# A block of attention and feed-forward on eight cores: another place for the residual sum, another order of attention's work, and smaller transfers

## The chip, the cores and the metric

The kernel runs on the 8 cores of one Trainium2 chip, and each core runs the same program on its own rows. A core has five engines that run side by side and wait for each other through semaphores: TensorE (PE in the profile), VectorE (DVE), ScalarE (ACT), GpSimd (POOL) and SyncE (SP), which issues the transfers. The metric is the time on the device of the slowest core, in microseconds (us).

## The reference

One transformer layer on x of shape 2 x 1024 x 512, in float32: a normed attention with 16 query heads and 4 key heads of 32 columns, rotary positions and a causal mask, then a normed feed-forward part whose weights are 4-bit codes with a scale for every 32 of them. Both are added to their input.

```python
x = x + attn(layernorm(x), wq, wk, wv, wo)
x = x + ffn(layernorm(x), gate_W, gate_s, up_W, up_s, down_W, down_s)

def attn(x, wq, wk, wv, wo):
    q, k, v = rope(x @ wq), rope(x @ wk), x @ wv
    a = where(future, -inf, q @ k.T / sqrt(32))
    return softmax(a) @ v @ wo

def ffn(x, gate_W, gate_s, up_W, up_s, down_W, down_s):
    Wg, Wu, Wd = (dequant(w, s) for w, s in ...)       # 4096 x 512, 4096 x 512, 512 x 4096
    return (gelu(x @ Wg.T) * (x @ Wu.T)) @ Wd.T
```

## The kernel before

Four cores share one of the two sequences. A core owns every fourth row of it, 256 rows in two tiles of 128, and computes the keys and values of all 1024 rows, eight tiles, itself. No data passes between cores.

All engines follow instruction lists written out by hand. The table `AT` gives a slot number from 0 to 70 to every piece of work of the norms, the projections and attention. Each engine goes through the slots in order, and in each slot through the kinds of work in the order of its code (`phase_a`, then `phase_b`). So the table sets nothing but the order on each engine; the waits on semaphores do the rest.

Products are made from split numbers: a float32 value goes into a high part, rounded to the format of TensorE's fast mode, and a low part, the difference. The high part is a copy on ScalarE, the low part a subtraction on VectorE or GpSimd. A product is three passes: high by high, low by high, high by low (`split_product`).

The start: SP issues one queue of loads (line 486): the first key tile, `w_kv` (512 KB) in one transfer, three key tiles, the rope table, `w_q` (1 MB) in one transfer, four more key tiles, the mask, codes and scales. A key tile goes through statistics (`stats`, VectorE), the inverse deviation (`deviation`, GpSimd), the norm (`xn`, ScalarE), a transposition (`xt`, TensorE), the split (`xt_hi` on ScalarE, `xt_lo` on VectorE) and the projection. The projections come in the order of four key tiles, a query tile, four key tiles, a query tile; the query tile's projection waits for all four low parts of `w_q` (`w_q_lo`, VectorE). While it has nothing else, TensorE runs warming products whose results nobody reads (`keep_warm`, line 1016).

Attention: for eight units (a row tile and a key head), TensorE makes scores twice, by query for the row maxima (`piece`) and by key for the probabilities (`key`), then the products with the values (`pv`). ScalarE does the exponentials, GpSimd clips at the diagonal.

The end of attention is named c: the results of a row tile are transposed (`c_at`), split (`c_at_hi` on ScalarE, `c_at_lo` on VectorE) and multiplied by wo (`c_proj`). Then come the residual sum `c_x` and its moments (VectorE, line 961), written into PSUM, epsilon and the inverse deviation on GpSimd (`c_deviation`), and the norm in three parts on VectorE (`c_xn`, line 967): the whole first tile, and two halves of the second (`C_NORM`). The parts are transposed (`c_xt`), split (`c_xt_hi`, `c_xt_lo`, lines 759 and 971) and feed the feed-forward part. ScalarE copies the residual sum from PSUM to SBUF (`c_kept`, line 756).

The feed-forward part has 16 groups. A group's three weight parts, gate, up and down, are unpacked and scaled on VectorE (`full_weights`), their high part is copied on ScalarE (`weight_high`) and their low part made on GpSimd (`weight_low`, line 588). Five parts are made ahead, during attention (`EARLY`, the kinds `w_full`, `w_high`, `w_low`). For the others GpSimd waits at the end of its list of slots:

```python
pool.wait_ge(c_xt_lo, len(C_NORM))
for i in range(GROUPS):
    if i > 0:
        weight_low(i, 2)
```

ScalarE has the same wait ahead of its own loop, then scales, a packing of codes and a square, and only then the high part for which GpSimd waits. At the very end VectorE adds the residual sum to each row tile's result, and SP stores the tile.

## Time and profile before

| What | Value |
|---|---|
| runs shown, 3 | 238.39, 255.89, 255.99 us, median 255.89 |
| the profiled execution | 238.91 us |
| its span, from the first instruction to the last, slowest core | 237.2 us (235.8 to 237.2 over the cores) |
| busy share of the span: PE, DVE, ACT, POOL | 97%, 78%, 69%, 76% |
| bytes read from HBM, mean rate | 22.74 MB, 98 GB/s |
| chain of work that ended last: POOL, PE, issue, DVE | 29%, 29%, 28%, 6% |

The span is measured on the slowest core; the time of an execution is longer by what lies around the span. A busy share is a mean over stages with different limits, so the rows below are taken from single stages. A matmul's end is modelled, and consecutive matmuls overlap, so "busy" for PE means that something was in it.

### The profile page before, as it was taken

The numbers are of one execution on the slowest core, as the hardware profiler recorded it, in microseconds if no ns is written. First come the engines' busy times: TensorE is split into PE (matmuls) and PEld (weight loads), VectorE is DVE, ScalarE is ACT, GpSimd is POOL, SyncE is SP. The second block draws the span as 40 slices with busy tenths as digits, with TensorE's granted clock in tenths as the row PEclk, the third lists the DMA queues.
The fourth block names the chain that finished last, engine by engine and source line by source line (L and its number), as shares of the span: only waits on it lengthen the run. The fifth ranks groups of instructions, "written<-read, shape, count | busy, mean of one in ns | idle before, by whom it ended". The sixth has DMA issues, their size and how long they took to land.

```text
span 237.2 us, 4600 instructions; the slowest of 8 cores (235.8 to 237.2 us)
## 1 busy us (share of the span) xinstructions
PE 230.1 (97%) x1605; PEld 193.7 (82%) x1605; DVE 185.8 (78%) x351; ACT 164.7 (69%) x253; POOL 180.5 (76%) x195
## 2 busy tenths in 40 slices
PE   7999799999999999999999999999999999999994
PEld 2479699776766657699999999998999999999983
DVE  1498899998956374899999999999999999773332
ACT  2595897887677855488778877887797786663230
POOL 6326992735546665539999999999999999999830
DMA  6997973100000022055254225522441310000002
GB/s 127 288 302 233 274 276 114 66 0 3 0 3 1 3 85 93 0 133 174 82 148 177 87 93 180 180 63 115 180 177 34 146 44 0 4 0 0 3 0 88
DMA packets 7206, 23.56 MB, mean 99 GB/s; under 512 B 784, under 2 KB 912, under 8 KB 6928
## 3 DMA queue, kind: packets, MB, share of 16 engines
q1 hardware_dynamic: 7184, 23.27, 30.4%
q8 instruction: 13, 0.21, 0.4%
q14 instruction: 9, 0.07, 0.1%
HBM read 22.74 MB, written 0.52 MB: 98 GB/s over the span
## 4 chain that ended last, share of the span: by engine, by line
POOL 29%; PE 29%; issue 28%; DVE 6%; DMA 3%; ACT 2%; POOLq 1%; SPq 0%; ACTq 0%
POOL gu_lo L592 13%; PE psum L1152 8%; POOL act_lo L652 7%; POOL dn_lo L592 6%; PE psum L1035 5%; PE psum L1126 5%; PE psum L1108 4%; DMA x_keys<-in_x_keys 3%; PE psum L1097 1%; DVE w_lo L811 1%; PE psum L1246 1%; PE psum L1019 1%; DVE lhs_lo L836 1%; POOL rstd L552 1%; POOL k_nat L580 1%
## 5 line engine op out<-in xcount | busy, mean ns | idle before, releaser
L592 POOL TENSOR_TENSOR gu_lo<-w,gu_hi 128x1024 fp32r<-128x1024 f32 x32 | 76.6, 2414 | 5.1 <-ACT gu_hi L725 5.1
L1035 PE MATMUL psum<-q_stacks,gu_hi 128*128 128x256 f32 x512 | 69.0, 277 | 0.1
L1035 PEld LDWEIGHTS psum<-q_stacks,gu_hi 128*128 128x128 f32 x512 | 64.3, 188 | 1.8 <-ACT q_stacks L759 0.5
L725 ACT ACTIVATE gu_hi<-w 128x1024 fp32r<-128x1024 f32 x32 | 33.8, 1056 | 12.1 <-DVE w L929 11.4
L1035 PE MATMUL psum<-q_stacks,gu_lo 128*128 128x256 f32 x256 | 39.6, 277 | 0.0
L592 POOL TENSOR_TENSOR dn_lo<-w,dn_hi 128x1024 fp32r<-128x1024 f32 x16 | 38.5, 2408 | 0.8 <-ACT dn_hi L725 0.8
L929 DVE TENSOR_TENSOR w<-values,psum 128x1024 f32<-128x1024 fp8e5 x28 | 33.9, 1212 | 2.4 <-POOL gu_lo L592 1.1
L1035 PEld LDWEIGHTS psum<-q_stacks,gu_lo 128*128 128x128 f32 x256 | 33.9, 188 | 0.0
L740 ACT ACTIVATE probs<-psum 128x512 f32<-128x512 f32 (+1 forms) x40 | 20.5, 550 | 8.6 <-PE psum L1126 6.3
L1246 PE MATMUL psum<-dn_hi,act_hi 128*128 128x512 f32 x64 | 26.1, 408 | 0.2 <-POOL act_lo L652 0.2
L1246 PE MATMUL psum<-dn_hi,act_lo 128*128 128x512 f32 x64 | 25.3, 395 | 0.0
L1246 PE MATMUL psum<-dn_lo,act_hi 128*128 128x512 f32 x64 | 25.3, 395 | 0.0
L711 ACT ACTIVATE packed<-codes 128x1536 uint8<-128x1536 uint8 x16 | 23.5, 1469 | 0.0
L652 POOL TENSOR_TENSOR act_lo<-y_buf,act_hi 128x512 fp32r<-128x512 f32 x16 | 20.8, 1302 | 3.4 <-ACT act_hi L795 3.4
L603 POOL TENSOR_SCALAR_AFFINE_SELECT probs<-probs 128x128 f32<-128x128 f32 x32 | 10.5, 344 | 14.0 <-ACT probs L740 13.6
L997 DVE SCALAR_TENSOR_TENSOR y_buf<-y_buf,psum 128x512 f32<-128x512 f32 x16 | 11.0, 687 | 12.3 <-ACT y_buf L786 12.0
L725 ACT ACTIVATE dn_hi<-w 128x1024 fp32r<-128x1024 f32 x16 | 17.0, 1063 | 4.5 <-DVE w L919 2.9
L919 DVE TENSOR_TENSOR w<-values,psum 128x1024 f32<-128x1024 fp8e5 x15 | 18.2, 1214 | 1.9 <-POOL dn_lo L592 1.1
L1152 PE MATMUL psum<-probs,v_parts 128*64 128x256 f32 (+3 forms) x192 | 19.6, 336 | 0.0
L795 ACT ACTIVATE act_hi<-y_buf 128x512 fp32r<-128x512 f32 x16 | 10.1, 634 | 10.8 <-DVE y_buf L1008 10.8
L857 DVE CUSTOM_DVE_ANT_0 psum<-psum,mask_q 128x512 f32<-128x512 f32 (+3 forms) x32 | 14.9, 516 | 2.9 <-PE psum L1108 2.9
L1152 PEld LDWEIGHTS psum<-probs,v_parts 128*64 128x64 f32 x192 | 11.1, 136 | 6.5 <-issue 3.2
(123 smaller groups left out, 444.9 us busy)
## 6 DMA issues: line engine op xcount, KB each, us to landing
codes<-in_codes SPq DMA_DIRECT2D x16, 768.0 KB, 5.4
gu_s<-in_gu_scales SPq DMA_DIRECT2D x16, 256.0 KB, 3.5
x_keys<-in_x_keys SPq DMA_DIRECT2D x8, 256.0 KB, 9.4
w_raw<-in_wq SPq DMA_DIRECT2D x1, 1024.0 KB, 10.9
wo_raw<-in_wo SPq DMA_DIRECT2D x1, 1024.0 KB, 7.6
w_raw<-in_wkv SPq DMA_DIRECT2D x1, 512.0 KB, 6.1
x_own<-in_x_own SPq DMA_DIRECT2D x1, 512.0 KB, 10.4
out<-x_own SPq DMA_DIRECT2D x2, 256.0 KB, 2.0
```

The lines of the kernel that those rows point to most:

```text
L592: pool.tensor_tensor(low_part_of(q, m), weight_slot(q, m)[:], f32(high_part(q, m)), ALU.subtract).then_inc(w_lo_part, 1)
L652: pool.tensor_tensor(act_lo[i % 2][:], y_buf[i % 2][:], f32(act_hi[i % 2][:]), ALU.subtract).then_inc(d_y_lo, 1)
L711: act.activation(packed[q % 2][:].bitcast(U8), codes[q % 2][:].bitcast(U8).rearrange("p (w b) -> p w b", b=4)[:, :, 0], ACT.Copy).then_inc ...
L725: act.activation(high_part(q, m), weight_slot(q, m)[:], ACT.Copy).then_inc(w_hi_part, 1)
L740: act.activation(probs[j % 4][:, 0:n], bank(3 + j % 2, n), ACT.Exp).then_inc(b_exp, 1)
L857: last = dve.tensor_tensor_reduce(scores, scores, mask_q[:, BANK - cols:], -1.0, -MASKED, ALU.add, ALU.min, maximum)
L919: dve.tensor_tensor(weight_slot(q, m)[:].rearrange("p (n c) -> p n c", n=2), value_columns(q, m).rearrange("p (n c) -> p n c", n=2), bank( ...
L929: dve.tensor_tensor(dst, values4, scale_columns(bank(GU_SCALES), m), ALU.mult).then_inc(w_full, 1)
L1035: mm = pe.matmul(dst, lhs(a, c), rhs(b, c), start=k == 0 and c == 0, stop=k == len(passes) - 1 and c == DC - 1)
L1126: mm = pe.matmul(bank(3 + j % 2, REP * (P - skip), before), k_stack[:, g * T + kb * P:g * T + (kb + 1) * P], q_stack[u][:, REP * skip:], s ...
L1152: mm = pe.matmul(acc[half * HALF_P:(half + 1) * HALF_P, skip // STEP:, :], v_parts[:, at:at + HALF_P], heads[:, :, half * HALF_P:(half + 1 ...
L1246: mm = pe.matmul(bank(6 + t), (act_hi, act_lo)[a][i % 2][:, e * OWN + t * P:e * OWN + (t + 1) * P], (dn_hi, dn_lo)[b][i % 2][:, e * D:(e + ...
```

## The change

The residual sum `c_x` is written over the own rows in SBUF and no longer into PSUM; the copies `c_kept` go. Its addition of epsilon moves from GpSimd to VectorE, behind the moments, and GpSimd makes `shift` (minus mean times inverse deviation) for these tiles as well. ScalarE norms the first tile and the second half of the second, with that shift (`c_xn_act`); VectorE norms the first half of the second. The first feed-forward product goes over its four chunks in two halves and begins when two of the three parts are copied. The warming products are fewer: 13 for 17 at the start, 12, 4 and 0 for 13, 6 and 0 behind the first key tiles, 6 for 14, then 4 new ones and 1 for 3 around the norm. `w_kv` comes in two transfers and `w_q` in four, ahead of the rope table; the second row tile is added and stored in two halves. Every entry of `AT` has new numbers, and `AFTER_A`, the slot from which two PSUM banks join the ring, goes from 22 to 26.

```diff
-AFTER_A = 22
+AFTER_A = 26
 AT = {
-    "stats": (0, 0, 0, 0, 5, 10, 11, 17),
+    "stats": (0, 0, 0, 0, 2, 10, 10, 18),
...
-            items += [(s, "c_proj", C_PARTS[n][0], (c_kept, C_PARTS[n][0] + 1)) for n in at("c_proj", s)
+            items += [(s, "c_proj", C_PARTS[n][0], (c_x, C_PARTS[n][0] + 1)) for n in at("c_proj", s)
...
+        NORM_BY_VECTOR, NORM_BY_SCALAR = (1,), (0, 2)
+
+        def normed(n):
+            if n in NORM_BY_VECTOR:
+                return c_xn, NORM_BY_VECTOR.index(n) + 1
+            return c_xn_act, NORM_BY_SCALAR.index(n) + 1
+
+        def out_parts(t):
+            return ((0, D),) if t < OWN_TILES - 1 else ((0, D // 2), (D // 2, D // 2))
...
-        WARM_START, WARM_TILES, WARM_NORM, WARM_SPLIT = 17, (13, 6, 0), 14, 3
+        WARM_START, WARM_TILES, WARM_NORM, WARM_FIRST, WARM_SPLIT = 13, (12, 4, 0), 6, 4, 1
...
+            def load_weights(own, src):
+                for k, done in enumerate(w_dma[own]):
+                    sp.dma_start(w_piece(w_raw, own)[:, k * D:(k + 1) * D], src[:, k * D:(k + 1) * D]).then_inc(done, 16)
+
             load_keys(0)
-            sp.dma_start(w_piece(w_raw, False), wkv_in).then_inc(w_dma[False], 16)
+            load_weights(False, wkv_in)
             for n in range(1, HALF):
                 load_keys(n)
+            load_weights(True, wq_in)
             sp.dma_start(rope[:], rope_in).then_inc(rope_dma, 16)
-            sp.dma_start(w_piece(w_raw, True), wq_in).then_inc(w_dma[True], 16)
...
+            stored = 0
             for t in range(OWN_TILES):
-                sp.wait_ge(d_out, t + 1)
-                sp.dma_start(out[t * P:(t + 1) * P, :], rows_of(True, t)).then_inc(out_dma, 16)
-            sp.wait_ge(out_dma, 16 * OWN_TILES)
+                for first, cols in out_parts(t):
+                    stored += 1
+                    sp.wait_ge(d_out, stored)
+                    sp.dma_start(out[t * P:(t + 1) * P, first:first + cols], rows_of(True, t)[:, first:first + cols]
+                                 ).then_inc(out_dma, 16)
+            sp.wait_ge(out_dma, 16 * stored)
...
-            def inverse_deviation(n, mean_sem, veps_sem, rstd_sem):
-                pool.wait_ge(mean_sem, n + 1)
-                pool.tensor_scalar(var_eps[:, n:n + 1], mean_var[:, 2 * n + 1:2 * n + 2], EPS, None,
-                                   ALU.add).then_inc(veps_sem, 1)
+            def inverse_deviation(n, veps_sem, rstd_sem, shift_sem):
                 pool.wait_ge(veps_sem, n + 1)
                 pool.tensor_tensor(rstd[:, n:n + 1], var_eps[:, n:n + 1], minus_half[:],
                                    ALU.pow).then_inc(rstd_sem, 1)
+                pool.wait_ge(rstd_sem, n + 1)
+                pool.tensor_scalar(shift[:, n:n + 1], mean_var[:, 2 * n:2 * n + 1], rstd[:, n:n + 1], -1.0, ALU.mult,
+                                   ALU.mult).then_inc(shift_sem, 1)
...
-                for t in at("c_kept", s):
-                    act.wait_ge(c_xn, norm_parts(t)[-1] + 1)
-                    act.activation(rows_of(True, t), bank(item_bank("c_proj", t)), ACT.Copy).then_inc(c_kept, 1)
+                for k in at("c_xn_act", s):
+                    n = NORM_BY_SCALAR[k]
+                    t = C_NORM[n][0]
+                    act.wait_ge(c_shift, t + 1)
+                    act.activation(strided(xn[t][:], n), strided(rows_of(True, t), n), ACT.Identity,
+                                   bias=shift[:, t:t + 1], scale=rstd[:, t:t + 1]).then_inc(c_xn_act, 1)
...
-                    x = bank(item_bank("c_proj", t))
+                    x = rows_of(True, t)
...
-                    dve.tensor_tensor(x, rows_of(True, t), x, ALU.add).then_inc(c_x, 1)
+                    dve.tensor_tensor(x, x, bank(item_bank("c_proj", t)), ALU.add).then_inc(c_x, 1)
                     dve.wait_ge(c_x, t + 1)
                     moments(x, t, c_stats, c_mean)
+                    dve.wait_ge(c_mean, t + 1)
+                    dve.tensor_scalar(var_eps[:, t:t + 1], mean_var[:, 2 * t + 1:2 * t + 2], EPS, None,
+                                      ALU.add).then_inc(c_veps, 1)
...
-                    passes = [(a, 0, c) for a in range(2) for c in chunks] + [(0, 1, c) for c in chunks]
+                    passes = [(a, 0, c) for part in (chunks[:DC // 2], chunks[DC // 2:]) for a in range(2) for c in part] \
+                        + [(0, 1, c) for c in chunks]
                 for k, (a, b, c) in enumerate(passes):
+                    if rhs_low_done and k == len(chunks):
+                        pe.wait_ge(c_xt_hi, len(C_NORM))
...
-            pe.wait_ge(c_xt_hi, len(C_NORM))
+            pe.wait_ge(c_xt_hi, len(C_NORM) - 1)
```

The order on VectorE at the start, from the first differences of the transposed rows (`lhs_lo`) to the first rope product, before. `w_lo` of 256 columns is a piece of `w_kv`'s low part, of 512 columns one of `w_q`'s; the statistics here are those of the fifth key tile.

```order
L836 TENSOR_TENSOR lhs_lo<-psum,lhs_hi 128x4x128 x2
L811 TENSOR_TENSOR w_lo<-w_raw,w_hi 128x256 x4
L836 TENSOR_TENSOR lhs_lo<-psum,lhs_hi 128x4x128 x2
L811 TENSOR_TENSOR w_lo<-w_raw,w_hi 128x512 x3
L803 BN_STATS stats<-x_keys 128x6
L805 BN_AGGR mean_var<-stats 128x2
L811 TENSOR_TENSOR w_lo<-w_raw,w_hi 128x512
L830 TENSOR_TENSOR by_cos<-psum,rope 128x128
```

The same place after the change.

```order
L852 TENSOR_TENSOR lhs_lo<-psum,lhs_hi 128x4x128
L827 TENSOR_TENSOR w_lo<-w_raw,w_hi 128x256
L852 TENSOR_TENSOR lhs_lo<-psum,lhs_hi 128x4x128
L827 TENSOR_TENSOR w_lo<-w_raw,w_hi 128x256 x3
L827 TENSOR_TENSOR w_lo<-w_raw,w_hi 128x512
L819 BN_STATS stats<-x_keys 128x6
L821 BN_AGGR mean_var<-stats 128x2
L852 TENSOR_TENSOR lhs_lo<-psum,lhs_hi 128x4x128 x2
L827 TENSOR_TENSOR w_lo<-w_raw,w_hi 128x512 x2
L846 TENSOR_TENSOR by_cos<-psum,rope 128x128
L846 TENSOR_TENSOR by_sin<-psum,rope 128x128
L827 TENSOR_TENSOR w_lo<-w_raw,w_hi 128x512
```

The statistics of the fifth key tile moved ahead of two differences of transposed rows and three of `w_q`'s four pieces, and the first pair of rope products stands ahead of the last piece.

The order on ScalarE at the end of attention, before: the last exponentials (`probs`), the results of a unit (`out_t`), the high parts of the transposed results (`lhs_hi`), high parts of early weights (`gu_hi`, `dn_hi`), then the copy of the residual sum and the high parts of the normed rows (`q_stacks`).

```order
L740 ACTIVATE probs<-psum 128x384 x2
L744 ACTIVATE out_t<-psum 128x4x2x32 x2
L752 ACTIVATE lhs_hi<-psum 128x2x128
L725 ACTIVATE gu_hi<-w_0 128x1024
L711 ACTIVATE packed<-codes 128x1536
L725 ACTIVATE dn_hi<-w_1 128x1024
L752 ACTIVATE lhs_hi<-psum 128x128 x2
L756 ACTIVATE x_own<-psum 128x512
L759 ACTIVATE q_stacks<-psum 128x4x128
L759 ACTIVATE q_stacks<-psum 128x2x128 x2
L756 ACTIVATE x_own<-psum 128x512
```

The same place after the change.

```order
L757 ACTIVATE out_t<-psum 128x4x2x32
L765 ACTIVATE lhs_hi<-psum 128x2x128
L738 ACTIVATE gu_hi<-w_2 128x1024
L738 ACTIVATE gu_hi<-w_0 128x1024
L765 ACTIVATE lhs_hi<-psum 128x128 x2
L724 ACTIVATE packed<-codes 128x1536
L738 ACTIVATE dn_hi<-w_1 128x1024
L771 ACTIVATE xn<-x_own,shift,rstd 128x512
L775 ACTIVATE q_stacks<-psum 128x4x128
L771 ACTIVATE xn<-x_own,shift,rstd 128x128x2
L775 ACTIVATE q_stacks<-psum 128x2x128 x2
```

A second early high part stands behind the high part of the second tile's first half, the packing and the last early high part moved behind the two last high parts of attention, the two copies of the residual sum are gone, and two parts of the norm came.

The order on GpSimd at the end of attention, before: the last clips, the low parts of early weights, epsilon and inverse deviation of the two own tiles.

```order
L603 AFFINE_SELECT probs<-probs 128x128 x8
L592 TENSOR_TENSOR gu_lo<-w_2,gu_hi 128x1024
L592 TENSOR_TENSOR gu_lo<-w_0,gu_hi 128x1024
L549 TENSOR_SCALAR var_eps<-mean_var 128x1
L552 TENSOR_TENSOR rstd<-var_eps,minus_half 128x1
L549 TENSOR_SCALAR var_eps<-mean_var 128x1
L552 TENSOR_TENSOR rstd<-var_eps,minus_half 128x1
L592 TENSOR_TENSOR dn_lo<-w_1,dn_hi 128x1024
```

The same place after the change.

```order
L616 AFFINE_SELECT probs<-probs 128x128 x4
L605 TENSOR_TENSOR gu_lo<-w_2,gu_hi 128x1024
L605 TENSOR_TENSOR gu_lo<-w_0,gu_hi 128x1024
L562 TENSOR_TENSOR rstd<-var_eps,minus_half 128x1
L565 TENSOR_SCALAR shift<-mean_var,rstd 128x1
L562 TENSOR_TENSOR rstd<-var_eps,minus_half 128x1
L565 TENSOR_SCALAR shift<-mean_var,rstd 128x1
L605 TENSOR_TENSOR dn_lo<-w_1,dn_hi 128x1024
```

The two early low parts keep their place ahead of the deviations, epsilon is gone from the list, and a shift follows each inverse deviation.

## Rows read from the trace of the kernel before

**Rows 1.** Busy time of each engine by stretch (us from the span's start); x: instructions.

```profile
0.00:24.00 24.00, 22.12 (x118) 14.82 (x119) 14.48 (x36) 13.45 (x25) 11.77 (x43) 1.00 0.82 238
24.00:94.70 70.70, 68.91 (x505) 51.80 (x505) 55.09 (x149) 54.05 (x106) 43.04 (x91) 1.00 0.23 76
94.70:99.80 5.10, 5.02 (x27) 2.75 (x26) 4.10 (x8) 2.06 (x5) 3.67 (x4) 1.00 0.00 0
112.00:218.00 106.00, 106.00 (x765) 98.72 (x764) 94.71 (x135) 80.64 (x100) 106.00 (x51) 1.00 0.29 98
```

The columns are length, PE, PEld (weight loads), DVE, ACT, POOL, granted TensorE clock, DMA share, GB/s.

**Rows 2.** The chain of waits, 94 to 99 us: start, length, what.

```profile
94.79 3.04 PE psum L1019 x14
...
98.33 0.61 ACT q_stacks L759
```

**Rows 3.** Instructions of POOL in order of time, end of attention: start, length.

```profile
89.81 2.40 POOL L592 TENSOR_TENSOR gu_lo<-w,gu_hi 128x1024 fp32r<-128x1024 f32 x1 [0.30 <-ACT gu_hi L725]
94.38 0.22 POOL L549 TENSOR_SCALAR var_eps<-mean_var 128x1 f32<-128x1 f32 x1 [2.17 <-DVE mean_var L805]
...
96.86 0.57 POOL L552 TENSOR_TENSOR rstd<-var_eps,minus_half 128x1 f32<-128x1 f32 x1
...
104.53 4.83 POOL L592 TENSOR_TENSOR gu_lo<-w,gu_hi 128x1024 fp32r<-128x1024 f32 x2 [4.76 <-ACT gu_hi L725]
```

**Rows 4.** Instructions of DVE in order of time, the own rows' norm.

```profile
94.83 0.69 DVE L961 TENSOR_TENSOR psum<-x_own,psum 128x512 f32<-128x512 f32 x1 [0.54 <-PE psum L1035]
95.56 0.70 DVE L803 BATCH_NORM_STATS2 stats<-psum 128x6 f32<-128x512 f32 x1
...
97.47 1.00 DVE L967 TENSOR_SCALAR xn<-psum,mean_var,rstd 128x256 f32<-128x256 f32 x2 [0.30 <-POOL rstd L552]
98.96 1.35 DVE L971 TENSOR_TENSOR q_stacks<-psum,q_stacks 128x512 fp32r<-128x512 f32 x3 [0.49 <-ACT q_stacks L759]
```

**Rows 5.** Instructions of ACT: a key tile's norm, then the end of attention.

```profile
10.87 0.81 ACT L694 ACTIVATE xn<-x_keys,shift,rstd 128x512 f32<-128x512 f32 x1 [2.15 <-POOL shift L560]
...
88.68 1.05 ACT L725 ACTIVATE gu_hi<-w 128x1024 fp32r<-128x1024 f32 x1
...
97.20 0.60 ACT L756 ACTIVATE x_own<-psum 128x512 f32<-128x512 f32 x1 [4.82 <-DVE xn L967]
```

**Rows 6.** Instructions of DVE in order of time, at the start.

```profile
15.10 1.40 DVE L836 TENSOR_TENSOR lhs_lo<-psum,lhs_hi 128x512 fp32r<-128x512 f32 x2
16.41 1.89 DVE L811 TENSOR_TENSOR w_lo<-w_raw,w_hi 128x512 fp32r<-128x512 f32 x3
18.22 0.69 DVE L803 BATCH_NORM_STATS2 stats<-x_keys 128x6 f32<-128x512 f32 x1
...
19.04 0.66 DVE L811 TENSOR_TENSOR w_lo<-w_raw,w_hi 128x512 fp32r<-128x512 f32 x1
19.61 0.28 DVE L830 TENSOR_TENSOR by_cos<-psum,rope 128x128 f32<-128x128 f32 x1
```

**Rows 7.** The key tiles' load issued between 4.3 and 5.1 us (it starts at 4.37).

```profile
L489 SPq DMA_DIRECT2D x_keys<-in_x_keys x1: 739/739/739, 4.4 to 4.4; - x1
...
DMA to landing us min/median/max: 11.7/11.7/11.7
```

**Rows 8.** Busy time by stretch again: w_q's load, then four key tiles.

```profile
11.20:14.50 3.30, 2.66 (x16) 1.41 (x15) 2.13 (x5) 2.99 (x6) 1.88 (x5) 1.00 0.93 291
14.50:18.10 3.60, 3.60 (x32) 3.60 (x33) 3.57 (x7) 3.50 (x8) 0.00 (x0) 1.00 0.99 317
```

**Rows 9.** Instructions of PE: the first warming products, and the first query product.

```profile
1.25 6.75 PE L1019 MATMUL psum<-attn 128*128 128x512 bf16 x17 [1.25 <-DVE attn L807]
...
20.44 0.51 PE L1035 MATMUL psum<-w_hi,lhs_hi 128*128 128x512 f32 x1
```

**Rows 10.** DMA issues of the page: KB each, us from issue to landing.

```profile
out<-x_own SPq DMA_DIRECT2D x2, 256.0 KB, 2.0
```

**Rows 11.** Instructions of POOL at the start: the fifth key tile's epsilon.

```profile
19.21 0.57 POOL L549 TENSOR_SCALAR var_eps<-mean_var 128x1 f32<-128x1 f32 x1 [5.74 <-DVE mean_var L805]
```

More of the change, by code:

```diff
@@ new lines @@
+    "stats": (0, 0, 0, 0, 2, 10, 10, 18),
+    "deviation": (2, 2, 2, 2, 2, 11, 16, 22),
+    "xn": (0, 1, 2, 2, 9, 10, 15, 21),
+    "xt": (0, 0, 1, 1, 2, 3, 5, 7),
+    "xt_hi": (2, 2, 4, 6, 10, 15, 18, 23),
+    "xt_lo": (0, 1, 2, 2, 17, 18, 20, 24),
+    "early": (0, 1),
+    "projection": (1, 1, 1, 1, 1, 4, 6, 9, 11, 13),
+    "v": (7, 8, 8, 8, 16, 23, 25, 26),
+    "rope": (5, 7, 8, 14, 14, 19, 21, 27, 30, 33),
+    "rotated": (4, 5, 10, 16, 18, 26, 26, 30, 37, 44),
+    "k_hi": (8, 9, 13, 15, 24, 24, 28, 36),
@@ L1010, in _ @@
                 dve.wait_ge(d_sum, t + 1)
-                dve.wait_ge(c_kept, t + 1)
-                dve.tensor_tensor(rows_of(True, t), rows_of(True, t), bank(6 + t), ALU.add).then_inc(d_out, 1)
+                dve.wait_ge(c_x, t + 1)
+                for first, cols in out_parts(t):
+                    rows = rows_of(True, t)[:, first:first + cols]
+                    dve.tensor_tensor(rows, rows, bank(6 + t, cols, first), ALU.add).then_inc(d_out, 1)
         @block.tensor
```

134 lines of the change are left out of this document (62 added, 72 removed).

## The prediction

> **What bounds the kernel now.** I read the busy times by stage first [rows 1]. TensorE is busy for 22.12 of the first 24 us and for 68.91 of the next 70.70, which is attention; in the feed-forward stretch it and GpSimd are both busy for 106.00 of 106.00. Only between 94.70 and 99.80 is its 5.02 us of work mostly filler: the chain of waits [rows 2] goes through 14 warming products there (3.04 us) while the other engines norm the rows. GpSimd, which paces the feed-forward part, stands still longer: it waits 4.76 us and begins at 104.53 [rows 3], because its first weight part there hangs on the last difference of VectorE (98.96 + 1.35 = 100.31) [rows 4] and on what ScalarE does after that. So a microsecond counts in three places: before TensorE is full, between attention's last product and GpSimd's restart, and behind the last product. The profiled execution took 238.91 us for a span of 237.2, so 1.7 lie around the span. The median of the runs shown, 255.89, is 7% above it and the lowest, 238.39, next to it; the sum is made against 238.91 and is meant for executions like that one.
>
> **The norm of the own rows.** Before, counted from the second tile: residual sum at 94.83, statistics from 95.56 [rows 4], GpSimd's inverse deviation from 96.86 for 0.57, so done at 97.43 [rows 3], two normed parts on VectorE (97.47, 1.00), then copies on ScalarE, then three differences on VectorE from 98.96 to 100.31 [rows 4]. From the inverse deviation to the last difference that is 2.88 us. Three things change.
> First, the addition of epsilon leaves GpSimd, where it took 0.22 [rows 3] and one more handing over. On VectorE I take about 0.2 for a 128x1 operation behind the aggregation: 0.1 saved.
> Second, ScalarE norms the first tile and half of the second. A whole tile costs it 0.81 [rows 5]; half a tile lies between 0.41 and 0.81, and I take 0.6. It must wait for GpSimd's shift, 0.3 behind the inverse deviation (a 128x1 row there takes 0.22), so it ends 0.3 + 0.05 + 0.6 = 0.95 behind it, against 1.04 before (98.47 less 97.43). VectorE's half, 0.5, lies beside that.
> Third, the first tile no longer waits in line with the second. Its copy and difference, of 128x512, come before the second tile is normed, so behind the second tile only short ones remain: 0.95, then 0.3 for two transposes and their way into PSUM, a copy of about 0.4, a difference of about 0.45 (half of the 0.69 of a whole tile [rows 4] is 0.35, plus the start). That is 2.1 instead of 2.88. With the 0.1, the last difference comes 0.9 earlier, and GpSimd's restart with it, since the code between them on ScalarE is unchanged. TensorE may begin about 1.1 earlier, as it asks for two of three copies, but GpSimd's pace takes the 0.2 back. Both ScalarE copies of the residual sum (97.20, 0.60 [rows 5], and another like it) go; they lay beside other work and give nothing by themselves.
> Bounds of this term: -1.3, if the handovers shrink too, and +0.4 by what follows. VectorE now reads SBUF where it read PSUM, beside GpSimd. The nearest row is GpSimd's 0.57 for an operation of the 0.22 form, at 19.21, while VectorE formed a difference of two SBUF tiles from 19.04 [rows 6, 11]: a delay of 0.35. If GpSimd's shift is held so, the term is -0.55. By the Trainium skill (SBUF — State Buffer, Who interferes with whom) a one-source VectorE operation that goes from SBUF to SBUF can take the port pair that it shares with GpSimd and hold it to its end; by that the whole 0.5 of the norm could stand before the shift, and the sum would be 0.5 higher. I keep -0.9.
>
> **The order of attention.** The table moves the same products. What it can give on TensorE is what TensorE loses: 70.70 - 68.91 = 1.79 us after 24 us [rows 1]. The lists begin alike and differ by a few places, so I take -0.3, between -1.8 (all idle time gone) and +1.0. The new places cost something on two engines.
> At the start, VectorE now takes the statistics of the fifth key tile ahead of two differences of transposed rows and three of w_q. That tile lands at 4.37 + 11.7 = 16.07 [rows 7]. Behind it stand the statistics (18.22 to 19.04, 0.82), two differences (15.10 to 16.41, 1.31), two of w_q (a third of 18.22 less 16.41 each, 1.20), a pair of rope products (0.28 each, 0.4 overlapped) and the last of w_q (0.66) [rows 6]: 16.07 + 4.4 = 20.5. The first query product needs all of w_q; TensorE reached it at 20.44 [rows 9], and the last difference was done at 19.70 [rows 6]. So the slack of 0.7 is used up, and what TensorE gains ahead of that point ends in a wait there: 0, from -0.2 to +1.0. Inverse deviations and rotations on GpSimd behind it come a little earlier, which is part of the -0.3.
> At the end, ScalarE's high parts of two weights stand behind the high part of attention's second tile; one was there already, at 88.68 for 1.05 [rows 5]. GpSimd then starts its two parts at 89.73 and needs 2 x 2.40 [rows 3]: free at 94.53. It began the first deviation at 94.38. So it is just in time, at 0; from here on the first tile's chain (deviation, shift, norm, transposes, copy) hangs on it.
>
> **The transfers.** w_kv in two and w_q in four are the same bytes ahead of the fifth key tile. While w_q came as 1 MB the queue gave 291 GB/s with the DMA engines 0.93 busy; while key tiles of 256 KB came, 317 and 0.99 [rows 8]. Small ones cost nothing there. The rope table now lands some 3.5 us later (1 MB at 291 GB/s), near 14.6; its readers come behind the first projections, on VectorE at 19.61 [rows 6]. Price 0. The mask and the codes keep their places in the queue; wo's load waits for w_q's last difference and slides 0.8, with its first use far behind.
> The last store took 2.0 us for 256 KB [rows 10], behind an addition of 0.69 on VectorE (the row at 94.83 has that form [rows 4]). In halves the second piece leaves about 0.1 later, since two short additions replace one, and is half as long. Between -0.9 (1.0 saved) and +0.5 (one more issue on SP of about 0.5, of which the first half's may still be running) I take -0.3.
>
> **Sum.** -0.9 - 0.3 + 0 + 0 - 0.3 = -1.5, so 238.91 - 1.5 = **237.4 us**, 0.6% less. A measurement of this kernel can tell about 2%, which is 4.8 us, from no change. The forecast's own range is 236.4 to 238.4.
>
> **The rivals.**
> A, slower than before: GpSimd comes late into the norm. Its two weight parts of 2.40 now stand between ScalarE's late high parts and the first deviation. From 94.53 on each microsecond that they are late moves everything behind; 0.9 later the term is gone, and 1.5 later the whole sum is. A high part that waits for one more 1.05 on ScalarE, or a VectorE that makes its weights late (it now unpacks and scales two of them near the end), gives that: 238.9 + 0.5 = 239.4, up to 240.5. Against it: VectorE is busy for only 55.09 of 70.70 us in attention [rows 1]. Chance 0.17.
> B: the reordering takes all of TensorE's idle time: 237.4 - 1.5 = 235.9. For it: TensorE's work stays the same, and it has some idle time to give [rows 1]; against it, the wait on w_q above. Chance 0.13.
> C: small transfers go one after another. At 2.0 each [rows 10], w_q takes 8.0 instead of 3.6 (1 MB at 291 GB/s) and w_kv 4.0 instead of 1.8: the fifth key tile lands 6.6 later, and 237.4 + 6.6 = 244.0. The key tiles [rows 8] speak against it. The Trainium skill (DMA: Bandwidth & Descriptors, Bandwidth) says "Batch DMAs to ≥1 MiB for ≥75% of peak"; the trace does not agree for transfers queued behind each other. Chance 0.04.
> D: fewer warming products leave TensorE's clock at its lower level. The first 17 took 6.75 us, 0.397 each [rows 9], against 3.04 / 14 = 0.217 later [rows 2], near the ratio of the two levels of 1.2 and 2.4 GHz, although the table says 1.00 throughout. With four fewer at the start and one fewer between the first two tiles, TensorE stands idle for some 1.6 us before 11.7. If the clock falls there, as much is lost as at the start, 17 x 0.18 = 3.1 at most: 240.5. In every later stretch of [rows 1] it stays at 1.00 with no such pause to test it. Chance 0.05.
> E: the norm's parts stay bound to the same waits and the half store gains nothing: 238.9. Chance 0.06.
>
> **How the numbers follow.** Forecast 0.55, A 0.17, B 0.13, E 0.06, D 0.05, C 0.04. The range from 235.4 to 239.6 holds the forecast, B, E and the cheaper half of A; C, D and the dear half of A are left out. Only C lies over 2% slower, with something for a D and A together: 0.05. Faster by over 2% needs the lower bounds of all terms at once (-1.3 - 1.8 - 0.2 - 0.9 = -4.2, still short of 4.8): 0.04. The rest is 0.91.
>
> **What will show it.** In the new profile the gap between attention's last product and the first feed-forward product should fall from about 5.1 to about 4, with ScalarE norming the first tile while VectorE takes the second's statistics; GpSimd's wait before its first feed-forward part should still be there and end at about 103.5. The first query product should begin near 20.4 behind a wait on VectorE. GpSimd's second early weight part should end within 0.3 of the first inverse deviation. Landing of the fifth key tile near 16 refutes C. If attention's last product ends more than 1 us away from 94.7, the order term was mis-sized.

## The result, and the profile after

The changed kernel took 240.15 us (median of 22 runs, 238.68 to 241.5), the kernel before 238.59 (median of the 16 of 22 that count; 238.78 over all). The ratio is 1.0056, with a 95% interval of 1.004 to 1.0072: some 1.3 us slower by the ratio and 1.6 by the medians, where 1.5 faster was forecast, and above the range given, which ended at 239.6. The ratios, and the medians if nothing else is said, leave out disturbed executions (two or more cores some 7% longer), like that of 255.89 ahead of the prediction; of experiment 4 there were only such executions, so its undisturbed cores alone are used.

The runs of the kernel before that count lie within 0.9 us of each other, those of the changed one within 2.8. The profile after (238.69 us, span 237.0, slowest core 2) is one of its quickest executions, so it shows less than the median does. Busy time by stretch on core 2, in the columns of [rows 1]:

```profile
0.00:24.00 24.00, 18.44 (x103) 13.07 (x104) 13.40 (x33) 12.59 (x25) 12.45 (x42) 1.00 0.78 221
24.00:94.70 70.70, 68.86 (x511) 53.07 (x510) 59.37 (x153) 54.69 (x106) 42.56 (x90) 1.00 0.29 82
94.70:99.80 5.10, 4.44 (x24) 2.59 (x24) 3.35 (x8) 2.93 (x6) 3.92 (x6) 1.00 0.00 0
112.00:218.00 106.00, 106.00 (x764) 98.73 (x763) 94.78 (x135) 80.58 (x100) 106.00 (x52) 1.00 0.38 99
```

The two long stretches look as before. The first has changed: TensorE is busy for 18.44 us where it was 22.12, and the bytes come at 221 GB/s where they came at 238. Microsecond by microsecond, while the first two pieces of `w_q` are on their way (core 2, where they land at 11.09 and 13.38; the last two columns are the DMA share and GB/s):

```profile
9.00:10.00 1.00, 0.93 (x5) 0.20 (x3) 0.97 (x3) 0.00 (x0) 0.01 (x1) 1.00 1.09 305
10.00:11.00 1.00, 0.00 (x0) 0.00 (x0) 0.97 (x3) 0.00 (x0) 0.82 (x3) 1.00 0.92 123
11.00:12.00 1.00, 0.00 (x0) 0.00 (x0) 0.46 (x2) 0.73 (x2) 0.83 (x3) 1.00 0.85 109
12.00:13.00 1.00, 0.86 (x6) 0.68 (x7) 0.40 (x1) 0.74 (x3) 0.73 (x4) 1.00 0.76 261
13.00:14.00 1.00, 1.00 (x9) 0.79 (x7) 1.00 (x3) 1.00 (x2) 0.79 (x2) 1.00 1.05 406
```

For two microseconds the DMA engines are busy for 0.92 and 0.85 of the time and move 123 and 109 GB/s, against 291 and 317 in [rows 8]; then they move 406. All eight cores have such a stretch: their lowest microsecond between 9 and 12 us is 74 to 109 GB/s, in the profile of before 206 to 287. So the fifth key tile lands late (core 2; its issue starts at 6.66, against 4.37 in [rows 7], since eleven issues stand ahead of it for seven, and SP takes some 0.4 to 0.7 us for each):

```profile
L494 SPq DMA_DIRECT2D x_keys<-in_x_keys x1: 738/738/738, 6.7 to 6.7; - x1
...
DMA to landing us min/median/max: 10.5/10.5/10.5
```

It lands at 17.15 (over the cores 16.4 to 17.2, before 15.0 to 16.9). VectorE, which now takes its statistics early, waits for it with three of `w_q`'s differences behind (core 2; [rows 6] is the same place before), and TensorE and GpSimd wait for VectorE:

```profile
15.39 0.69 DVE L827 TENSOR_TENSOR w_lo<-w_raw,w_hi 128x512 fp32r<-128x512 f32 x1 [0.16 <-ACT w_hi L672]
17.18 0.69 DVE L819 BATCH_NORM_STATS2 stats<-x_keys 128x6 f32<-128x512 f32 x1 [1.09 <-DMA x_keys<-in_x_keys]
...
20.79 0.68 DVE L827 TENSOR_TENSOR w_lo<-w_raw,w_hi 128x512 fp32r<-128x512 f32 x1
```

```profile
21.52 0.62 PE L1060 MATMUL psum<-w_hi,lhs_hi 128*128 128x512 f32 x1 [0.66 <-DVE w_lo L827]
```

```profile
18.18 0.23 POOL L572 TENSOR_SCALAR var_eps<-mean_var 128x1 f32<-128x1 f32 x1 [4.29 <-DVE mean_var L821]
```

Core 0 shows something that no core of the kernel before had in its profile ahead of 230 us. TensorE stands idle from 9.89 to 11.87, for 1.98, and a little later its granted clock is at the lower level of 1.2 GHz (0.50 in the third column from the right):

```profile
9.90:11.80 1.90, 0.00 (x0) 0.00 (x0) 1.25 (x4) 0.80 (x2) 1.55 (x5) 1.00 0.77 97
...
12.40:15.70 3.30, 3.30 (x14) 2.39 (x12) 3.09 (x7) 2.53 (x4) 1.03 (x3) 0.50 1.02 385
15.80:17.00 1.20, 1.20 (x12) 1.20 (x12) 0.42 (x2) 0.58 (x2) 0.00 (x0) 1.00 1.04 390
```

Over the 22 runs, 28 of 176 cores have a mean granted clock of 0.986 to 0.993, which such a fall gives; their spans are 237.9 on average, those of the other cores 236.7. In 10 of the 22 runs the slowest core is one of them.

The end of attention came out in the order that was forecast. ScalarE, VectorE and GpSimd on core 2, then the last attention product and the first feed-forward one (start, length; compare [rows 3 to 5]):

```profile
96.14 0.81 ACT L771 ACTIVATE xn<-x_own,shift,rstd 128x512 f32<-128x512 f32 x1 [1.10 <-POOL shift L565]
97.80 0.60 ACT L775 ACTIVATE q_stacks<-psum 128x512 fp32r<-128x512 f32 x1 [0.84 <-PE psum L1235]
98.29 0.62 ACT L771 ACTIVATE xn<-x_own,shift,rstd 128x256 f32<-128x256 f32 x1
98.89 0.38 ACT L775 ACTIVATE q_stacks<-psum 128x256 fp32r<-128x256 f32 x1
99.51 0.38 ACT L775 ACTIVATE q_stacks<-psum 128x256 fp32r<-128x256 f32 x1 [0.24 <-PE psum L1235]
```

```profile
94.65 0.15 DVE L981 TENSOR_SCALAR var_eps<-mean_var 128x1 f32<-128x1 f32 x1
...
97.69 0.42 DVE L987 TENSOR_SCALAR xn<-x_own,mean_var,rstd 128x256 f32<-128x256 f32 x1 [0.67 <-POOL rstd L562]
...
99.92 0.42 DVE L991 TENSOR_TENSOR q_stacks<-psum,q_stacks 128x256 fp32r<-128x256 f32 x1 [0.20 <-ACT q_stacks L775]
```

```profile
90.45 4.78 POOL L605 TENSOR_TENSOR gu_lo<-w,gu_hi 128x1024 fp32r<-128x1024 f32 x2 [2.65 <-ACT gu_hi L738]
95.20 0.54 POOL L562 TENSOR_TENSOR rstd<-var_eps,minus_half 128x1 f32<-128x1 f32 x1
95.84 0.27 POOL L565 TENSOR_SCALAR shift<-mean_var,rstd 128x1 f32<-128x1 f32 x1
97.10 0.55 POOL L562 TENSOR_TENSOR rstd<-var_eps,minus_half 128x1 f32<-128x1 f32 x1 [0.99 <-DVE var_eps L981]
97.75 0.40 POOL L565 TENSOR_SCALAR shift<-mean_var,rstd 128x1 f32<-128x1 f32 x1
...
104.47 2.42 POOL L605 TENSOR_TENSOR gu_lo<-w,gu_hi 128x1024 fp32r<-128x1024 f32 x1 [3.98 <-ACT gu_hi L738]
```

```profile
94.76 0.39 PE L1060 MATMUL psum<-wo_hi,lhs_lo 128*128 128x512 f32 x1
...
99.33 0.59 PE L1060 MATMUL psum<-q_stacks,gu_hi 128*128 128x256 f32 x2
```

From these I take marks on every core and average over the eight cores of a profile:

| Mean over eight cores, us | before | after | exp. 5 | exp. 6 | exp. 11 | exp. 9 |
|---|---|---|---|---|---|---|
| first query product starts | 19.73 | 21.13 | 20.43 | 20.27 | 19.53 | 19.70 |
| last attention product starts | 93.66 | 94.38 | 94.42 | 93.54 | 93.51 | 92.97 |
| from there to the first feed-forward product | 5.36 | 4.56 | 5.36 | 4.57 | 4.47 | 4.55 |
| from there to GpSimd's restart | 10.11 | 9.69 | 10.09 | 9.71 | 9.61 | 9.69 |
| GpSimd's restart to the last product's start | 129.03 | 129.04 | 129.05 | 129.05 | 129.07 | 129.07 |
| last product's start to the end | 3.59 | 3.52 | 3.59 | 3.51 | 3.49 | 3.51 |

The norm gives 0.42 where it counts, and attention ends 0.72 later.

### The profile page after: what moved, and what is told of

Its sections match the earlier page's. It is cut to its first block, busy times and chain, and to the rows that moved or that the text cites. A ratio compares the mean times of both kernels' runs of the same rounds, so it can differ in the third digit from the quotient of the medians.

```text
span 237.0 us, 4580 instructions; the slowest of 8 cores (236.2 to 237.0 us)
## 1 busy us (share of the span) xinstructions
PE 225.6 (95%) x1592; PEld 192.6 (81%) x1592; DVE 188.2 (79%) x352; ACT 165.2 (70%) x253; POOL 181.6 (77%) x195
## 4 chain that ended last, share of the span: by engine, by line
POOL 33%; issue 28%; PE 26%; DMA 4%; ACT 3%; SPq 2%; DVE 2%; POOLq 1%; DVEq 0%; ACTq 0%
POOL gu_lo L605 15%; POOL act_lo L665 7%; PE psum L1177 7%; POOL dn_lo L605 6%; DMA x_keys<-in_x_keys 4%; PE psum L1151 4%; PE psum L1133 4%; PE psum L1060 3%; PE psum L1122 2%; SPq L498 1%; PE psum L1273 1%; PE psum L1070 1%; POOL k_nat L593 1%; PE psum L1204 1%; POOL probs L616 1%
## 5 line engine op out<-in xcount | busy, mean ns | idle before, releaser
L738 ACT ACTIVATE gu_hi<-w 128x1024 fp32r<-128x1024 f32 x32 | 33.7, 1057 | 12.1 <-DVE w L945 11.4
L1060 PE MATMUL psum<-q_stacks,gu_lo 128*128 128x256 f32 x256 | 40.1, 276 | 0.0
```

The costliest lines, as they stand in the source:

```text
L738: act.activation(high_part(q, m), weight_slot(q, m)[:], ACT.Copy).then_inc(w_hi_part, 1)
L1060: mm = pe.matmul(dst, lhs(a, c), rhs(b, c), start=k == 0 and c == 0, stop=k == len(passes) - 1 and c == DC - 1)
```

## The experiments

Three theories went in: that fewer warming products let the clock fall (the prediction's rival D), that the new order costs the time, and that the new transfers do. A fourth, that the pieces are slow because they are strided, came out of the first four runs. Ratios are to the kernel before, with their interval; "mean core" is the mean span of undisturbed cores without a fall of the clock (236.3 before, 236.68 changed), "falls" the count of cores with a mean granted clock under 0.995 (before, 5 of 832).

**1, 2. The warming products.**

```diff
-        ... = 13, (12, 4, 0), 6, 4, 1     # experiment 1, in the changed kernel
+        ... = 17, (13, 6, 0), 6, 4, 1
-        ... = 17, (13, 6, 0), 14, 3       # experiment 2, in the kernel before
+        ... = 13, (12, 4, 0), 14, 3
```

Expected of 1: 

> The changed kernel with the old warming counts at the start: 17 for 13, then 13, 6, 0 for 12, 4, 0. Warming theory (in a share of executions TensorE's clock falls on some core while the projections begin, because TensorE stands idle for about 2 us before its second key tile; the slowest core sets the time): the median comes down from 240.15 to 238.5 to 239.2, the runs lie within 0.6 of each other as those of the kernel before do, and no core shows the granted clock at 0.5 before 20 us. Order theory (VectorE's new order at the start and attention's new order cost it): unchanged, 239.8 to 240.5, with the wide spread of 238.7 to 241.5. Transfers theory (w_q in four ahead of the rope table): unchanged as well.

Expected of 2: 

> The kernel before with only the changed kernel's warming counts at the start (13, then 12, 4, 0). Warming theory: the median goes from 238.78 to about 240 and the runs spread over 2 to 3 us, with the granted clock at 0.5 for some us on some core. Order theory and transfers theory: 238.6 to 239.0 with a spread under 0.8, as before.

Measured: 1 is 240.03, ratio 1.0066 [1.0041, 1.0091], with 5 falls in 48 cores; 2 has the ratio 0.9998 [0.9984, 1.0012] and no fall in 92. The warming theory is out: neither the time nor the falls hang on these products.

**3, 4. The order.** In 3, `"stats"` has 4 for 2 as its fifth entry; 4 takes the old numbers of `AT` and the old `AFTER_A`, but for the entries of the new norm, which stand where it needs them (`c_xn_act` at 65 and 67, `c_x`, `c_xn` and `c_xt_lo` at 70, `c_xt_hi` at 66 to 68).

Expected of 3: 

> The changed kernel with the statistics of the fifth key tile behind w_q's third difference on VectorE instead of ahead of it; nothing else differs. Order theory: the first query product begins about 1.0 earlier, at 20.0 to 20.5 instead of 20.8 to 21.5, attention ends 0.5 to 0.7 earlier, and the median falls to about 239.5. Warming theory: the spread of 238.5 to 241.5 stays, and the median falls by at most 0.3, since the cores whose clock falls set it. Transfers theory: 240.1.

Expected of 4: 

> The changed kernel with the old order of the start and of attention (all of the table's old entries, with the new norm's entries at the places that they need); new norm, split loads, half stores and the smaller warming counts stay. Order theory: the norm's gain of 0.8 is no longer given back, so the time is 238.0, or 239.3 if the wide spread stays. Warming theory: the spread stays and the median lies between 239.0 and 240.0. If the new order was worth something by itself, the time is above 240.15.

Measured: 3 begins the first query product at 20.15 in the mean, 0.98 earlier, as the order theory had it, and yet takes 239.98, ratio 1.0056 [1.0041, 1.0071], with 11 falls in 48 cores; why the earlier product gains nothing, the marks behind experiment 15 show. In 4, the 30 undisturbed cores have 8 falls, and the others a mean span of 236.12, 0.56 less than in the changed kernel. So something besides the order makes the clock fall and the spans scatter. All four profiles of kernels with the loads in pieces have a microsecond under 150 GB/s between 9 and 12 us on half of their cores or more; experiment 2, with whole loads, has none.

**5, 6, 7. The loads alone.** 5 puts the pieces into the kernel before, 6 takes them out of the changed one, 7 only moves the rope table back:

```diff
-            load_weights(True, wq_in)
             sp.dma_start(rope[:], rope_in).then_inc(rope_dma, 16)
+            sp.dma_start(w_piece(w_raw, True), wq_in).then_inc(w_dma[True], 16)   # 6; w_kv whole as well
+            load_weights(True, wq_in)                                             # 7
```

Expected of 5: 

> The kernel before with its loads of w_kv and w_q in two and four column pieces (2 KB out of each row of 4 or 8 KB); the rope table keeps its place ahead of w_q, and all else is as before. Theory of the column pieces (the first pieces move at about 100 GB/s from about 9 to 12 us, which no kernel with whole loads shows, so that everything behind them lands late and TensorE stands idle at the start): such a stretch appears on most cores, the fifth key tile lands 0.5 to 1.5 later than before (15.0 to 16.9), some cores show a granted clock of 0.5 for 3.4 us before 25 us, and the median is 0.8 to 1.6 above that of before. Order theory (the new order alone costs it): no such stretch matters, the time is within 0.3 of before.

Expected of 6: 

> The changed kernel with w_kv and w_q in one transfer each and the rope table ahead of w_q, as before; new norm, order, half stores and smaller warming counts stay. Theory of the column pieces: no stretch under 200 GB/s between 9 and 12 us, the fifth key tile lands at 15.0 to 16.9, no core shows the granted clock at 0.5 before 25 us, the runs lie within 0.8 of each other, and with the norm's 0.8 now left the median is 237.6 to 238.2. Order theory: the median stays at 239.5 to 240.2.

Expected of 7: 

> The changed kernel with the rope table loaded ahead of w_q, as before; w_kv and w_q stay in pieces. Theory of the column pieces: unchanged, 239.7 to 240.4, the slow stretch is still there and only comes 1 us later. If the rope table's place is what costs it: 238.0 to 238.8.

Measured: 5 is 240.12, ratio 1.0056 [1.0032, 1.008], with 4 falls in 56 cores, and four of its cores have the stretch between 9 and 12 us (74 to 97 GB/s); 6 is 238.1, ratio 0.9972 [0.9954, 0.9989], no fall in 92 cores, mean core 235.56; 7 is 240.02, ratio 1.0056 [1.0032, 1.008], 16 falls in 64. The pieces cost what the change lost, in either kernel, and the rope table's place doesn't. Not all of 6 came as expected: its runs lie within 1.1 us, and over its cores the lowest microsecond is 142 to 299 GB/s, on two of them under 200. The stretch on its core 2, to be held against that of the changed kernel above:

```profile
9.00:10.00 1.00, 1.00 (x6) 0.43 (x5) 0.96 (x3) 0.00 (x0) 0.82 (x3) 1.00 1.06 281
10.00:11.00 1.00, 0.40 (x2) 0.00 (x0) 0.40 (x2) 0.78 (x2) 0.83 (x3) 1.00 0.88 265
11.00:12.00 1.00, 0.91 (x6) 0.68 (x7) 0.45 (x1) 0.74 (x3) 0.73 (x4) 1.00 1.04 352
```

**8, 9, 12, 13, 16. What it is about the pieces.** 8 cuts by rows, 9 keeps the pieces and stores each as one block in HBM, 12 splits `w_q` only, 13 cuts `w_q` into two pieces of 4 KB columns (`w_kv` whole), 16 is 12 with 256 bytes behind each row of `w_q` in HBM:

```diff
-    w_piece(w_raw, own)[:, k * D:(k + 1) * D], src[:, k * D:(k + 1) * D]
+    w_piece(w_raw, own)[k * n:(k + 1) * n, :], src[k * n:(k + 1) * n, :]     # 8, n = 32 rows of w_q
+    w_piece(w_raw, own)[:, k * D:(k + 1) * D], src[k * P:(k + 1) * P, :]     # 9, HBM holds piece behind piece
...
-        "wq": by_partition(a["attn_wq"])
+        "wq": np.pad(by_partition(a["attn_wq"]), ((0, 0), (0, 64)))          # 16
```

Expected of 8: 

> The changed kernel with w_kv in two and w_q in four transfers by rows (64 and 32 rows, whole rows of 4 and 8 KB each) in place of columns; the first high part of each waits for all of its transfers. Sizes and number of the transfers are those of the changed kernel. Theory of the column pieces (what costs is the 2 KB taken out of a long row): no stretch under 200 GB/s, the fifth key tile at 15.5 to 17, clock and spread as in the kernel before, 237.6 to 238.5. Theory of small transfers (256 KB each go slower than 1 MB, whatever their form): as the changed kernel, 239.7 to 240.4.

Expected of 9: 

> The changed kernel with its loads still in two and four transfers of 256 KB in the same places, but w_kv and w_q laid out in HBM so that each piece is one contiguous block (2 KB rows behind each other, as the key tiles have them). Theory of the strided pieces (a transfer that takes 2 KB out of every row of 4 or 8 KB is slow where the rows are read for the first time): no stretch under 200 GB/s, the pieces of w_q land 0.6 to 0.8 apart, the fifth key tile at 15 to 16.5, no granted clock of 0.5 before 25 us, and the time is 237.5 to 238.3. Theory of the number of transfers (a queue with four more of them ahead of the key tiles is slow whatever they hold, as the split by rows was): 239.5 to 241.3.

Expected of 12: 

> The changed kernel with w_kv in one transfer again; w_q stays in four column pieces ahead of the rope table. Theory of the strided pieces: the slow stretch stays, as its packets are those of w_q's first piece, while the key tiles ahead of it land 0.3 to 0.5 earlier and TensorE's pause ahead of the second key tile is shorter: 239.2 to 240.0, with the fifth key tile as late as in the changed kernel (16.4 to 18.5). If the two pieces of w_kv are what delays the start: 238.0 to 238.5.

Expected of 13: 

> The changed kernel with w_kv whole and w_q in two column pieces of 4 KB out of each row of 8 KB, ahead of the rope table. With four pieces of 2 KB and w_kv whole it was 239.19, with whole loads and the rope table ahead 238.1. If the first reading of rows at a stride costs (the first piece takes about as long as all of w_q, some 3 us, and the second 1.3 more): a stretch of about 200 GB/s or less for 2 to 3 us, the fifth key tile at 15.8 to 17, and 238.5 to 239.2. If the narrow piece costs, and 4 KB are wide enough: no stretch under 200 GB/s, the fifth key tile at 15 to 16, and 237.8 to 238.3.

Expected of 16: 

> The changed kernel with w_kv whole and w_q in four column pieces ahead of the rope table, as in the run that split only w_q (239.19), but with w_q's rows in HBM 8448 bytes apart instead of 8192. If the distance of 8 KB is what makes the first piece slow: no stretch under 200 GB/s between 8 and 13 us, the fifth key tile at 14.5 to 16, and 237.7 to 238.3. If it is the first reading of the rows: the stretch stays, and 238.9 to 239.5.

| Experiment | median, us | ratio and interval | lowest GB/s of 9 to 12 us, over the cores | fifth key tile lands, us | falls |
|---|---|---|---|---|---|
| 8, by rows | 241.31 | 1.0094 [1.0058, 1.013] | 127 to 238 | 15.2 to 20.5 | 6 of 48 |
| 9, contiguous | 237.97 | 0.9966 [0.995, 0.9982] | 252 to 326 | 14.5 to 15.9 | 1 of 96 |
| 12, only `w_q` | 239.12 (239.19 over all) | 1.0015 [0.9998, 1.0033] | 70 to 279 | 14.9 to 18.0 | 3 of 92 |
| 13, two wide pieces | 238.49 | 0.9993 [0.998, 1.0005] | 152 to 265 | 14.5 to 16.7 | 1 of 92 |
| 16, padded rows | 238.15 | 0.9983 [0.9973, 0.9994] | 143 to 199 | 15.2 to 16.4 | 0 of 100 |

Core 2 of 9, and below it of 16, in the same stretch:

```profile
10.00:11.00 1.00, 0.18 (x1) 0.00 (x0) 0.66 (x2) 0.42 (x1) 0.73 (x4) 1.00 1.02 346
11.00:12.00 1.00, 0.55 (x5) 0.54 (x6) 0.31 (x3) 0.88 (x2) 0.82 (x3) 1.00 1.04 296
```

```profile
10.00:11.00 1.00, 0.40 (x2) 0.00 (x0) 0.88 (x2) 0.84 (x2) 0.83 (x3) 1.00 0.90 176
11.00:12.00 1.00, 0.97 (x7) 0.73 (x8) 0.51 (x1) 0.74 (x2) 0.73 (x4) 1.00 0.86 240
```

9 has as many transfers of the same size in the same places as the changed kernel and is no slower than whole loads (0.9966 against 0.9972 in 6, well within the intervals). So neither the number nor the 256 KB costs, but the strided columns: 2 KB out of every row of 8 KB of `w_q`, and of 4 KB of `w_kv`. The row distance has a part in it: with 8448 bytes (16) the stretch is still there, on most cores at nearly twice the lowest rate of 12, the fifth key tile lands with less scatter, and 1.0 us of the median of 12 is gone. But the mean core gains only 0.2 (235.78 against 235.98), and the four pieces still take 4.9 us for 5.2 in 12. Both of the last expectation's theories thus held in part. `w_q` alone makes about half of the price (12 against 6 and the changed kernel); that the two pieces of `w_kv` make the rest follows only by difference, as no run splits them alone. In 12 the fifth key tile landed on most cores earlier than the 16.4 that was expected at the least. Cut by rows (8) there is a price of its own, which I had not expected: on core 2 the four transfers of 32 rows landed at 10.3, 11.4, 12.7 and 13.8, about 1.2 us or 220 GB/s each, and ScalarE had to wait for the last. Why is open.

**10, 11, 14, 15. The other terms.** 10 is 6 with `w_low` (60, 65, 67, 70, 70), GpSimd's fourth early low part behind the deviations; 11 is 6 with the old order; 14 is the kernel before with 9's contiguous pieces; 15 is 9 with `w_low` as in 10, `"stats"` 5 for 2 at the fifth key tile and `w_q_lo` (1, 3, 3, 4).

Expected of 10: 

> The changed kernel with whole loads and the rope table ahead (238.1 in its own run), and GpSimd's fourth early low part (2.4 us) behind the two inverse deviations instead of ahead of them. If GpSimd comes late into the norm (rival A of the prediction), its first inverse deviation begins 0.4 earlier behind VectorE's epsilon, and the time falls by 0.3 to 0.5, to 237.6 to 237.8. If the second row tile's chain alone sets the end, where GpSimd was already free, nothing changes: 238.0 to 238.2, or 0.1 less.

Expected of 11: 

> The changed kernel with whole loads, the rope table ahead and the old order of the start and of attention; what stays of the change is the norm, the halves of the last store and the smaller warming counts. As predicted (norm -0.9, order -0.3, store -0.3): 0.3 above the changed kernel with whole loads, so about 238.4, and 0.4 to 1.2 below the kernel before. If the new order is a loss by itself: 237.4 to 237.9, below the new order with whole loads. If the norm is what is left of the change and the order worth nothing: 238.0 to 238.2. Where executions are disturbed, the spans of undisturbed cores answer: 235.56 was their mean with the new order and whole loads, 236.29 in the kernel before.

Expected of 14: 

> The kernel before with w_kv and w_q in two and four contiguous pieces; order, norm, store, warming and the rope table's place are as before. With the same pieces taken as columns it was 240.12, with whole loads 238.7. If the price belongs to the strided loads alone: no slow stretch, 238.2 to 238.8 (the pieces let ScalarE and VectorE begin earlier, which the old order hardly uses). If splitting costs by itself in this order: 239.2 to 240.1.

Expected of 15: 

> The changed kernel with contiguous pieces (237.97 in its own run), VectorE's order at the start changed so that all four low parts of w_q come ahead of the fifth key tile's statistics and the first rope products, and GpSimd's fourth early low part behind the inverse deviations. If the start term of the prediction was right in kind (the statistics ahead of w_q's low parts hold up the first query product, as TensorE's wait of 0.71 on w_q there shows): the first query product begins 0.5 to 0.7 earlier, at 18.7 to 19.6, and the time is 237.3 to 237.6. If attention is bound elsewhere and takes that back: 237.8 to 238.1.

Measured: 10 is 238.32, ratio 0.9981 [0.9967, 0.9995]; from the last attention product to GpSimd's restart it is 9.61 for 9.71 in 6, so GpSimd's lateness is worth 0.1, and the time itself shows no gain over 6. 11 is 237.99 (238.24 over all), ratio 0.9972 [0.9959, 0.9985], mean core 235.59 against 235.56 in 6: with whole loads the new order gives nothing and takes nothing. 14 has one undisturbed run, 238.39, and a last attention product at 93.60 as before, so the old order makes nothing of the earlier pieces and is not hurt by them; one run is no more than a look. 15 missed: 238.58, ratio 0.9994 [0.9979, 1.0008], the first query product at 19.68 as in 9, the last attention product at 94.03 (92.97 in 9), and 14 falls in 96 cores. The traces show the wait. GpSimd makes the fifth key tile's inverse deviation ahead of its sums of rope products (`k_nat`), and with the late statistics it waits for the mean (core 0 of 9, below it of 15):

```profile
16.03 0.23 POOL L572 TENSOR_SCALAR var_eps<-mean_var 128x1 f32<-128x1 f32 x1 [3.60 <-DVE mean_var L821]
18.81 1.59 POOL L593 TENSOR_TENSOR k_nat<-by_cos,by_sin 128x64 f32<-128x64 f32 x4 [0.43 <-DVE by_sin L846]
```

```profile
19.49 0.23 POOL L572 TENSOR_SCALAR var_eps<-mean_var 128x1 f32<-128x1 f32 x1 [6.11 <-DVE mean_var L821]
20.82 1.17 POOL L593 TENSOR_TENSOR k_nat<-by_cos,by_sin 128x64 f32<-128x64 f32 x4
```

The third of these sums starts at 20.12 in 9 and at 21.09 in 15 (means over the cores), 0.97 later, and the last attention product follows 1.06 later. It is a mark for all runs: in the 18 profiles, on 129 of the 130 cores whose clock does not fall before attention ends, the last attention product starts 72.8 to 73.0 us behind it, while the distance from the first query product is anything from 72.9 to 74.3. Experiment 3 left the mark where it was (21.53 for 21.51), so its earlier query product gained nothing.

## Why the prediction was wrong

**The step that failed** is "The transfers": the same bytes at no price, because key tiles of 256 KB had come at 317 GB/s [rows 8]. That row was the wrong neighbour. A key tile is one block of HBM; a piece of `w_q` is 2 KB out of each of 128 rows 8 KB apart. The runs put 1.3 to 2.1 us in place of the 0 (before to 5, and 6 to the changed kernel). From the landing of what stands ahead of `w_q` to that of its last part, the strided pieces took 5.3 us (mean core of the changed kernel), the whole load 4.0 (6), the contiguous pieces 3.2 (9). The price comes in two parts: later loads for every core (attention ends 0.76 later in 5 than before, 0.84 later in the changed kernel than in 6; GpSimd's third sum, behind the fifth key tile's statistics, is 0.73 and 0.82 later) and a scatter between cores and executions, of which the slowest core takes the worst.

**Rival C** had the right place and the wrong mechanism: it let small transfers go one after another, for 6.6 us. The Trainium skill's rule (DMA: Bandwidth & Descriptors, Bandwidth) that DMAs be batched to 1 MiB speaks for whole loads here, but it goes by size, and size is not what cost: the four contiguous pieces of 256 KB in experiment 9 lost nothing. Nearer is another row of that page of the Trainium skill (Latency and other measured facts), by which copies between HBM tensors slow down where rows lie a large power of two apart and recover with a padding of 4 KiB, not with one of 192 B; it names distances from 512 KiB up. Here rows 8 KB apart were slow, and 256 bytes of padding took away part of it (experiment 16).

**Rival D** was right that the clock can fall and wrong about why. Falls came mostly with the late loads: 28 of 176 cores in the changed kernel, none of 92 when the loads are whole (6), none of 92 when only the warming products go (2). But experiment 15, with contiguous loads, has 14 of 96, so late loads are not the only way to them. In the profiles of the changed kernel and of experiments 1, 3, 7 and 13, all seven falls ahead of 25 us came on cores where TensorE had stood idle for 1.84 to 2.82 us shortly before; four other such pauses there (1.84 to 2.91), one in 8 (2.22) and one in 12 (1.87) were followed by none. The pauses in the profiles of the kernel before and of 2, 6 and 9 stay at 1.63 or less, and there is no fall. The profile of experiment 15 has one, at 25.7 us, with pauses of 1.32 and 0.71 ahead of it, so the pause is not all of it. Cores with a fall took 1.2 us longer in the mean (237.9 against 236.7), less than the 3.1 allowed; how much of that is the fall and how much the late loads was not separated.

**The norm** went the right way: -0.9 was forecast, and it is -0.8 for TensorE (5.36 to 4.56) but -0.42 for GpSimd, which sets the pace from there on (129.03 and 129.04 from its restart to the last product's start). The end of the inverse deviation to the last difference was to be 2.1 and is 2.69 on core 2 (97.65 to 100.34): the shift starts 0.1 late and takes 0.40 while VectorE norms its half, against 0.27 without, ScalarE's half ends 1.26 behind the deviation (0.95 forecast), of which 0.14 is the first tile's copy, which still stands ahead of it (98.15 to 98.29), and two transposes with their way into PSUM take 0.60 (0.3 forecast). The bound of 0.35 from VectorE's neighbourhood [rows 11] was thus used to 0.13. That is a hold to the end of VectorE's norm: the shift starts 0.06 behind the norm's start and ends 0.04 behind its end (98.15 and 98.11), on every core within 0.01 of that, and most of the norm's 0.42 lay beside the shift's own 0.27. The Trainium skill's rule on the shared port pair (SBUF — State Buffer, Who interferes with whom), by which the one that comes first keeps the pair for its whole instruction, agrees with it.

**Rival A** named the right place: GpSimd's two early low parts end at 95.23, 0.4 behind VectorE's epsilon. But only the first row tile waits there, and the second sets the end: 0.1.

**The order**, -0.3 forecast, is 0 with whole loads (11 against 6): GpSimd's third sum comes 0.15 later (20.69 for 20.54), and the way from there to the last attention product is 0.12 shorter. The start term worked out its wait well and took the wrong path: the first query product stands behind a wait on VectorE, at 20.27 in 6 for the 20.5 forecast, 0.74 later than in 11, and costs nothing at the end (with late loads it is 21.13). What counts there is GpSimd, which had waited 5.74 us for the fifth key tile's mean before the change already [rows 11]; the prediction has its rotations only as coming "a little earlier".

**The store**, -0.3 forecast, is -0.07 (3.59 to 3.52).

With -0.42, 0 and -0.07 the change without its loads is worth about -0.5; 6 gives 0.9972 of 238.7, or -0.7 [-1.1, -0.3]. The sum had the right sign there and twice the size, and the term priced at nothing decided.

## What to carry to other kernels

Price a split load by a row of a transfer with the same shape in HBM, row distance included, not by one of the same size; read GB/s microsecond by microsecond, because a mean over the load hides the stretch. If pieces are wanted, store them piece by piece: the same split cost 1.3 to 2.1 us with strided pieces and nothing with contiguous ones. To find what a stage hangs on, look for the mark from which the distance to its end is the same in every run. And a time that is the slowest of eight cores pays for scatter: look at the spread of the runs and at the cores' clocks before at the one profiled execution.

## What the runs showed of the hardware

On every core of the changed kernel one of `w_q`'s first two strided pieces was slow and the other three were not: the first on cores 1, 3, 5 and 6 (it landed 3.1 to 4.6 us behind the key tile ahead of it), the second on cores 0, 2, 4 and 7 (2.3 to 3.3 us behind the first), the others 0.5 to 1.0 apart. On core 2 the rate was 123 and 109 GB/s from 10 to 12 us and 406 from 13 to 14. So it is not the first reading of the rows as such; why one piece is slow, and which, is open.

Some GpSimd operations of 128x1 ran longer beside a VectorE operation and ended just behind it: the second tile's shift, 0.40 us for 0.27, ended 0.04 to 0.05 behind VectorE's norm on all eight cores, and the fifth key tile's shift, 0.77 us, ended 0.05 behind a difference of two SBUF tiles, also on all eight.

The clock can fall although TensorE had much to do: on core 0 it was busy for 8.29 of the 8.69 us ahead of a pause of 1.98, and worked at 1.2 GHz from 12.3 to 15.7 us.
